# Last attention: POOL waits for the first three of each four gathers, the fourth on its own semaphore

**Profiler page.** One profiled execution on the slowest core, in us unless ns is written; L12 is line 12 of the kernel. 1 busy time (PEld: TensorE's weight loads), 2 busy tenths in 40 slices (PEclk: granted clock), 3 DMA queues, 4 the chain that ended last, 5 costly groups with the idle time before them and its releaser, 6 DMA issues. The chain is left out here.

```text
span 2121.6 us, 45174 instructions
## 1 busy us (share of the span) xinstructions
PE 1476.4 (70%) x13291; PEld 1265.3 (60%) x13291; DVE 1359.9 (64%) x3516; ACT 1035.8 (49%) x2313; POOL 1282.1 (60%) x1384
## 2 busy tenths in 40 slices
PE   3566667777777777667758928776787777777763
PEld 3455555565555665555558917676676677667763
DVE  5777777777777777777778768855444344444433
ACT  3445444444444454444549128725655555555540
POOL 1677777777777777777729014625555555555551
PEclk8788998888888888888879959966777777777775
DMA  6233333333333333333212000141111111211110
GB/s 122 75 81 79 80 83 81 81 79 80 79 85 79 80 79 80 84 80 80 69 48 77 25 3 2 59 92 41 43 40 41 42 42 41 42 41 42 22 22 21
DMA packets 126436, 128.43 MB, mean 61 GB/s; under 512 B 81780, under 2 KB 89128, under 8 KB 126045
## 3 DMA queue, kind: packets, MB, share of 16 engines
q0 software_dynamic: 37824, 64.91, 15.1%
q1 hardware_dynamic: 62934, 54.96, 8.5%
q10 hardware_dynamic: 25542, 6.81, 1.4%
HBM read 116.63 MB, written 9.93 MB: 60 GB/s over the span
## 5 line engine op out<-in xcount | busy, mean ns | idle before, releaser
L634 POOL DMA_INDIRECT shared<-kv_tab,idx x784 | 764.5, 975 | 290.1 <-issue 238.3
L2265 POOL DMA_INDIRECT count<-att_tab,count x302 | 290.7, 963 | 252.2 <-DMA count<-att_tab,count 141.2
L837 PE MATMUL bank<-key_hot,lo_hot 128*128 128x350 f16 x784 | 180.9, 335 | 291.4 <-DVE count L698 235.4
L837 PEld LDWEIGHTS bank<-key_hot,lo_hot 128*128 128x128 f16 x784 | 55.9, 97 | 376.5 <-issue 363.0
L698 DVE TENSOR_TENSOR count<-count,bank 128x350 f32 x392 | 205.3, 524 | 82.1 <-PE bank L837 37.3
L770 ACT ACTIVATE lo_dist<-iota_neg,tile_lo 128x128 f16<-128x128 f32 x784 | 238.5, 389 | 0.0
L683 DVE TENSOR_SCALAR key_hot<-iota_key,tile_key 128x350 f16<-128x350 f16 x784 | 196.1, 321 | 0.0
L2624 ACT ACTIVATE shared<-shared 128x128 f32<-128x128 bf16 x384 | 165.0, 484 | 33.7 <-PE bank L2769 27.9
L852 PEld LDWEIGHTS bank<-hots,msg 128*65 128x65 f32 x1568 | 169.4, 206 | 0.4 <-DVE msg L725 0.4
L852 PE MATMUL bank<-hots,msg 128*65 128x64 f32 x1568 | 168.9, 290 | 0.0
L2769 PEld LDWEIGHTS bank<-shared 128*128 128x128 f32 x768 | 155.3, 259 | 16.7 <-issue 5.6
(11 more groups left out here) (523 smaller groups left out, 3209.1 us busy)
## 6 DMA issues: line engine op xcount, KB each, us to landing
shared<-in_edge_attr SPq DMA_DIRECT2D x97, 256.0 KB, 3.1
shared<-kv_tab,idx POOLq DMA_INDIRECT x784
shared<-lo_tab SPq DMA_DIRECT2D x24, 512.0 KB, 3.8
count<-att_tab,count POOLq DMA_INDIRECT x302, 2.5
qwin<-q_tab ACTq DMA_DIRECT2D x196, 16.0 KB
kv_tab<-count SPq DMA_DIRECT2D x1, 1600.0 KB, 10.4
idx<-in_src SPq DMA_DIRECT2D x97, 4.0 KB, 1.6
g_edge<-att_tab,count POOLq DMA_INDIRECT x96, 2.5
```

The costliest lines, as they stand in the source:

```text
L634: nc.gpsimd.indirect_dma_start(kv[:, s, c, :], None, kv_tab, bass.IndirectOffsetOnAxis(ap=idx[:, s, c:c + 1], axis=0)).then_inc(kv_in[s], 16)
L837: last = nc.tensor.matmul(bank[6 + q % 2][:, 0:KC], lo_hot[:, c, :], key_hot[:, c, :], start=i == 0, stop=i == GT - 1)
L2265: nc.gpsimd.indirect_dma_start(ring[s][:, j, 0:D + 2], None, att_tab[1], bass.IndirectOffsetOnAxis(ap=src_i[:, t:t + 1], axis=0)).then_inc ...
```

**Old kernel.**

| what | value |
|---|---|
| median of 3 runs | 2128.1 us (2120.18 to 2133.02) |
| the profiled execution | 2123.42 us |
| its span | 2121.6 us |
| busy share of the span: PE, DVE, ACT, POOL | 70%, 64%, 49%, 60% |
| mean granted TensorE clock, as a share of the full one | 0.798 |

**Reference program.**

```
z = h @ W_fc.T
a = z[src] @ blk[0] + z[dst] @ blk[K] + ex @ w_e + (terms of the moments)
att = where(a > 0, a, SLOPE * a)
expv = exp(att - segment_max(att, dst)[dst])
w = expv / segment_sum(expv, dst)[dst]
out = segment_sum(w[:, None] * (z[src] + ez), dst)
```

**Modification.** POOL still issues four gathers and then waits. The fourth of each four now adds to a semaphore of its own for each slot, `rows3_last[s]`, and the wait asks only for the gathers that are not a fourth: the first three of this group and of those before it in the slot. The wait behind the last two gathers of the last unit is gone. DVE, which takes the rows, now waits for both counts in place of one. Seven semaphores are added.

```
-        rows3, spread_in = [short_sem(f"e_rows{i}") for i in range(SLOTS)], [short_sem(f"e_spread{i}") for i in range(2)]
+        rows3, rows3_last = ([short_sem(f"e_rows{of}{i}") for i in range(SLOTS)] for of in ("", "_last"))
+        spread_in = [short_sem(f"e_spread{i}") for i in range(2)]
...
-        def gathered(i):
-
-            return 16 * (UT * (i // SLOTS) + tiles_of(i))
+        def first_rows(i, n):
+
+            k = UT * (i // SLOTS) + n
+            return 16 * (k - k // 4)
+
+        def last_rows(i, n):
+
+            return 16 * ((UT * (i // SLOTS) + n) // 4)
...
                         nc.gpsimd.indirect_dma_start(ring[s][:, j, 0:D + 2], None, att_tab[1], bass.IndirectOffsetOnAxis(ap=src_i[:, t:t + 1], axis=0)
-                                                     ).then_inc(rows3[s], 16)
-                        if j % 4 == 3 or j == tiles_of(i) - 1:
-
-                            pool.wait_ge(rows3[s], 16 * (UT * (i // SLOTS) + j + 1))
+                                                     ).then_inc((rows3_last if j % 4 == 3 else rows3)[s], 16)
+                        if j % 4 == 3:
+
+                            pool.wait_ge(rows3[s], first_rows(i, j + 1))
...
                     n = tiles_of(j)
-                    dve.wait_ge(rows3[j % SLOTS], gathered(j))
+                    dve.wait_ge(rows3[j % SLOTS], first_rows(j, n))
+                    dve.wait_ge(rows3_last[j % SLOTS], last_rows(j, n))
                     arguments(ring[j % SLOTS][:, 0:n, D], punit(j), cols_p[:, 0, j % PS, 0:n], arg_p)
```

More of the change, by code:

```diff
@@ L2828, in build @@
                                       konst_in, konst_ok, reach_ok, reach_moved, top_in, top_ok, lim_ok, lim_top, table_in, acc_clear, terms_ok, parts_ok,
-                                      *rows3, *spread_in, lo_ok3, u_ok3, u_used, arg_d, prob_d, arg_p, prob_p, hot_d, hot_p, key_ok3, low_ok, main_ok,
+                                      *rows3, *rows3_last, *spread_in, lo_ok3, u_ok3, u_used, arg_d, prob_d, arg_p, prob_p, hot_d, hot_p, key_ok3, low_ok, main_ok,
                                       quad_added, cleared3, sum_d, sum_d_added, sum_p, sum_p_added, ea_put])
```

**Predicted.** The prediction took POOL's gathers, waiting for their own landings, as the bound: span 2121.6 - 123.8 = 1997.8, plus 1.8 outside the span 1999.7, plus 4.7 to the runs' median, 2004 us. The range was 1988 to 2036.

**After the run.** Run time went down by 5.5%.

The changed kernel takes 2009.3 us, the median of 10 runs (1999.65 to 2019.66); the kernel before took 2124.3 us beside it, also in 10 runs. The ratio is 0.945, with an interval of 0.942 to 0.948: 115 us less. The forecast was 2004 us, from 2128.1, the median then known. The profiled execution of the changed kernel took 2008.12 us, its span 2006.3 (before: 2123.4 and 2121.6).

A forecast was written before the change was run, and what follows sets the result against it.

The forecast's parts named there:

- POOL's stream bounds the loop: Last attention's loop: other engines wait for POOL's gathers, and POOL waits 193.4 us for its own landings, in 99 waits.
- The wait becomes 1.25 us shorter: POOL's wait after each fourth gather: third landing releases it 1.25 us earlier, group 5.29 us, 123.8 us over 99 waits.
- I leave them: 15 us of POOL's waits are longer ones, left unchanged because the 512 KB transfers still run; without them the gain is 139.
- The rate of issue: POOL's denser gathers: nothing charged for stretching; at the worst 398 gathers at 975 ns cost 12 us.
- rival 5: DVE's wide operation at L2319 holds a gather 0.75 us in each of 24 units, losing 18 us: 2022 us; chance 0.03.
- The gathers' end: POOL's gathers in the changed kernel's profile were to run from 1411 to about 1952 us.
- DVE's second wait and the semaphores: DVE's extra wait lies under its 10.37 us wait, at most 8 us uncovered; clearing seven more semaphores taken as nothing.
- What is late next: The loop's own turn, about 20.4 us a unit, starts some 13 us late; POOL still ends later by 10 us.
- rival 1: The loop becomes the bound: 2014 us at 21.4 us a unit, 2036 at 22.5; chance 0.15.
- No change (2): Third landing reaches POOL only with the fourth's; a group stays 6.54 us and the time 2128 us; chance 0.03.
- slower (4): All third landings take the longest wait's 4.21 us, a group 6.71 us: 17 us more, 2145 us; chance 0.03.
- Longer landings (3): Gathers land later since the queue never drains, each 0.1 us costing 10 us; 0.6 us later gives 2064; chance 0.04.

The follow-up runs named there:

- run 12: The changed kernel without SP's lo_tab transfers from the third unit on, DVE's wide comparison running whole on old data: 1993.1 us, ratio 0.939.
- run 6: The changed kernel with DVE's wide comparison cut from 2048 to 128 columns from the third unit on, SP's transfer whole: 2019.9 us, ratio 0.952.
- run 9: The changed kernel with both DVE's comparison cut to 128 columns and SP's transfer cut to 32 KB from the third unit on: 2006.2 us, ratio 0.944.
- run 11: The changed kernel with POOL waiting for all four gathers, first on the fourth's semaphore, then on the first three's: 2124.2 us, ratio 0.9987.
- run 4: The changed kernel with SP's transfer cut from 512 KB to 32 KB from the third on, DVE's operation as wide: 1994.8 us, ratio 0.943.
- run 10: The changed kernel with SP's transfer cut to 32 KB from the third on, a repeat of run 4: 2000.1 us, ratio 0.941.
- run 2: The changed kernel with POOL waiting for all four gathers, first on the first three's semaphore, then on the fourth's: 2163.5 us, ratio 1.023.

**Why the prediction was right, and where it was off.**

**POOL's stream bounds the loop: right.** The saving of the span is in the stream to 0.2 us, and the table shows it for every kernel, down to one with no wait on POOL.

**The wait becomes 1.25 us shorter: right in the median** (1.80 to 0.55), and the median group takes 5.25 us for the 5.29 forecast. **The sum over 99 waits was mis-sized:** 118.5 us instead of 123.8. The failing step is "I leave them", of the 15 us in longer waits; they grew to about 21. Its reason, the transfers of 512 KB, holds for most of them: run 12 shows that they need a transfer, and runs 6 and 9 that the size counts, though 32 KB make long waits as well. What it missed is that the change moves the transfer within the group. Behind DVE's operation and its transfer 20 long waits begin now, and 10 did before. Before, 18 of the 21 transfers beside the stream started 1.75 us ahead of the fourth gather, for which POOL waited; now 14 of 21 start 0.6 to 1.0 us behind the third's start, for which it waits. That this is why they grew fits the rows of run 6; it wasn't tried by itself.

**The rate of issue: nothing was charged, and it was 2.7 us,** 0.7% of the gathers' 381.4. The longest gather is the third of the stage, 2.66 us at 1416.89 beside DVE's fourteen operations, as the fourth was before. The wide operation stretches gathers in the loop too:

```profile
1534.26 0.75 DVE L2325 TENSOR_SCALAR ad_row<-shared,iota_col 128x2048 bf16<-128x2048 bf16 x1 [0.22 <-issue]
1534.46 1.37 POOL L2271 DMA_INDIRECT g_edge<-att_tab,count  x1 [0.30 <-issue]
```

Six gathers that start 0.14 to 0.55 us behind this operation's start take 1.01 to 1.43 us, and each ends 1.57 us behind it, wherever it began, as if held until the operation is over. One that starts within 0.04 us of it keeps its 0.94 (1623.30), and rival 5's row against, at 1738.43, was such a one. The Trainium skill's "SBUF — State Buffer", section "Who interferes with whom", says that of a VectorE operation in a two-port mode and a GpSimd instruction the one issued first has the shared ports for its whole length and the other is blocked. The six rows agree with it; for the gathers that start together with the operation the measured 0.94 decides. From 1578.88 us on the gathers start with the operation or just ahead of it. So the gathers beside the 24 operations lose 3.1 us in all, where before they lost 1.0, and not 18: of the two sums weighed there, 124 and 106, this term stands near the first. Rival 5 was right in its mechanism and far off in its size.

**The gathers' end: forecast about 1952, measured 1963.5.** It is 11.2 us later: 2.95 by the later start, 5.3 by the waits, 2.7 by the gathers, 0.3 by the gaps. The later start didn't count in the time, because the tail came out 2.7 shorter.

**DVE's second wait and the semaphores: nothing, right** (run 11, 0.9987).

**What is late next: right in the outcome.** The loop never became the bound (rival 1). It caught up earlier than was forecast, though.

```profile
1540.59 2.11 PE L2807 MATMUL bank<-shared,count 128*68 128x6 f32 x32
...
1554.06 0.18 DVE L2434 TENSOR_TENSOR shared<-g_edge,count 128x16 f32<-128x16 f32 x1 [1.55 <-DMA g_edge<-att_tab,count]
...
1559.16 2.19 PE L2807 MATMUL bank<-shared,g_edge 128*68 128x6 f32 x32
1578.80 2.35 PE L2807 MATMUL bank<-shared,g_edge 128*68 128x6 f32 x32 [2.73 <-DVE shared L2473]
```

Unit 4's sum starts at 1540.59, near the 1538.5 given as the earliest. But the unit's last gather started at 1527.86, so by the median landing its rows were there at about 1530.4 and not at 1523.8. DVE took them at 1532.89 without a wait, waits again for unit 5, and PE waits again for unit 6, at 1578.80. The 13 us by which the loop was to be late were about 7 (PE's sum starts 6.8 us behind DVE's last step of unit 4, at 1533.78), and they were worked off in two units and not over 20. From unit 4's sum to unit 5's it is 18.57 us, with a sum of 2.1 to 2.4 us in these three units and 2.1 to 3.8 in the later ones. Rows are taken at 1577.44 and, 17 units later, at 1947.56: 21.8 us a unit, of which PE waits 2.6, so its turn is about 19.2. That is 0.9 us less than the 20.1 forecast from the mean, and more than the 17.7 of the faster row. The margin to POOL is 2.6 us and not 0.8, in part because POOL itself takes 21.8 us a unit and not 21.16.

DVE's wait, about 140, came out at 143.7. PE's at the sum is 49.2 / 19 = 2.6 us a unit: of the two values forecast nearest to the one for a short sum, 3, although not all sums were short.

**The other rivals.** No change (2) and slower (4) would have shown an idle time of 1.8 or more; it is 0.55. Longer landings (3) are what the missing 5 us are, in some 28 places and not in all: 5 us and not 60.

**The base.** The forecast was made from 2128.1, and ten runs give 2124.3, 3.8 lower. The saving was thus forecast at 124 and is 115; the two errors partly cancel in the time, 2009.3 for 2004. That part is luck: on the profiled execution, 1999.7 was forecast and 2008.1 measured.

**What it did not see.** It asked how long POOL waits, and not what for. Nothing needs these waits: with none the kernel takes 1960.7 us, 46 us less than the change on the same chip, and the change gets 117 of the 163 us that were there.

**What to carry to other kernels.**

When an engine that issues transfers waits for its own landings, ask who reads the rows: if the reader waits by itself, and the issuer still waits for a free buffer ahead of refilling it, the wait for landings only empties the pipe. Here waiting for an older transfer (the second of four) or for none was worth more than moving the wait by one. Read the price of a wait from the gap between its median and the plain issue gap, times the number of groups, and compare the sum of the stream with the span to see whether it all reaches the end. Two waits that both stop cost more than one here, so put the one that ends last first.

**What the runs showed of the hardware that was not expected.**

- Two waits in a row at which POOL stops twice cost 0.34 us a group more than one (319.9 against 286.3 us of idle time over 99 groups); a wait already met costs nothing (gaps of 0.305 us with it and without).
- A transfer on SP's queue makes POOL's wait for a gather beside it longer, and the size and the place count: without one the median wait is 0.53 us (run 12); where one starts 0.1 to 0.55 us behind the gather's start it is 1.50 us with 32 KB and 2.26 with 512 KB (runs 9 and 6); where one starts 0.6 to 1.05 us behind it, 1.14 and 1.33 (runs 4 and 10, and the change).
- A shorter operation on DVE made the kernel slower, 2019.9 for 2007.0 us. With it the transfer starts 0.34 us behind the third gather and not 0.76, and the waits hold 89.9 us and not 72.3.
- A gather that starts 0.14 to 0.55 us into DVE's wide comparison of 0.75 us takes 1.01 to 1.43 us in the change and ends 1.57 us behind the comparison's start, whenever it began. In run 2, where the gather beside it starts 0.43 to 0.45 us into it in 20 of 24 units, it takes 1.12 to 1.13 us there and not 0.94.
- Where a packet listed as "q8 instruction" starts 0.3 to 2.0 us ahead of POOL's wait, 38 of 49 waits are above 0.75 us, without one 20 of 514; an association, with no run that removed the packets.
- POOL's gathers run without any wait at 1.27 us each in the mean (0.944 and a gap of 0.305 in the median), with landings at 2.4 us in the median, so that by estimate (2.4 / 1.27) about two are under way at a time.
